# Transposes of P by DMA, x by plain loads with casts on VectorE, and Wout loaded in halves, in a transformer block

**Profile.** How to read it: one execution, slowest core, us unless ns; L and a number is a source line. 1 busy time by engine, 2 the same in 40 slices (tenths; PEclk the granted TensorE clock), 3 DMA queues, 4 the chain that set the end, 5 groups by cost and what they waited for, 6 DMA issues and landing times.

```text
span 2309.7 us, 33359 instructions; the slowest of 8 cores (2298.9 to 2309.7 us)
## 1 busy us (share of the span) xinstructions
PE 2198.4 (95%) x12808; PEld 1178.8 (51%) x13024; DVE 872.9 (38%) x1851; ACT 682.6 (30%) x788; POOL 89.2 (4%) x101
## 2 busy tenths in 40 slices
PE   2899999999999879999999999999999999999996
PEld 1566766676667534444444444444444444444442
DVE  0155555555555645412213213223214123123556
ACT  0243434343443421241231230320330420511415
POOL 2000000000000123100000000000000000000000
PEclk9999999999999889999999999999999999999998
DMA  9613122222121464420020120110110110200413
GB/s 168 94 20 56 20 38 38 38 38 38 19 50 26 62 151 146 157 87 19 19 73 19 37 64 10 38 63 10 55 55 1 60 51 1 83 28 1 146 37 146
DMA packets 40730, 130.47 MB, mean 56 GB/s; under 512 B 4224, under 2 KB 12416, under 8 KB 35328
## 3 DMA queue, kind: packets, MB, share of 16 engines
q0 software_dynamic: 19984, 67.64, 14.0%
q1 hardware_dynamic: 20592, 60.69, 8.1%
HBM read 153.48 MB, written 16.78 MB: 74 GB/s over the span
## 4 chain that ended last, share of the span: by engine, by line
PE 94%; DMA 2%; issue 1%; DVE 1%; POOL 0%; another core or an unknown queue 0%; ACT 0%; DVEq 0%; POOLq 0%; ACTq 0%
PE ps L825 38%; PE ps L884 16%; PE ps L672 10%; PE ps L698 9%; PE ps L813 5%; PE ps L686 5%; PE ps L740 3%; PE ps L782 3%; PE ps L715 2%; PE ps L870 2%; DMA AXa<-xkv 2%; DMA wst<-wqk 0%; DVE AWa L498 0%; PE ps L799 0%
## 5 line engine op out<-in xcount | busy, mean ns | idle before, releaser
L825 PE MATMUL ps<-AZa,wst 128*128 128x512 bf16 x4014 | 881.1, 379 | 7.5 <-DVE AZa L528 3.3
L825 PEld LDWEIGHTS ps<-AZa,wst 128*128 128x128 bf16 x4096 | 400.6, 98 | 486.2 <-issue 3.3
L884 PE MATMUL ps<-AZa,AWa 128*128 128x512 bf16 x1755 | 386.0, 379 | 1.9
L430 ACT ACTIVATE gsb<-ps,gsc_s 128x512 f32<-128x512 f32 x128 | 80.9, 683 | 933.7 <-PE ps L825 933.7
L576 DVE SCALAR_TENSOR_TENSOR AWa<-ps,usc_s,gsb 128x512 bf16<-128x512 f32 x128 | 90.2, 747 | 699.8 <-PE ps L825 699.8
L884 PEld LDWEIGHTS ps<-AZa,AWa 128*128 128x128 bf16 x1792 | 175.3, 98 | 211.5
L672 PE MATMUL ps<-AXa,wst 128*128 128x512 bf16 x1006 | 235.2, 385 | 47.3 <-DMA AXa<-xkv 41.2
L698 PE MATMUL ps<-wst,AXa 128*128 128x256 bf16 x2048 | 233.4, 273 | 0.9 <-DMA wst<-wv 0.2
L698 PEld LDWEIGHTS ps<-wst,AXa 128*128 128x128 bf16 x2048 | 200.3, 98 | 30.1 <-issue 0.6
L601 DVE TENSOR_TENSOR AXa<-ps,AXa 128x512 f32<-128x512 f32 x192 | 130.5, 690 | 189.5 <-PE ps L884 167.2
L672 PEld LDWEIGHTS ps<-AXa,wst 128*128 128x128 bf16 x1024 | 101.2, 99 | 167.6 <-issue 54.0
(11 more groups left out here) (74 smaller groups left out, 1163.6 us busy)
## 6 DMA issues: line engine op xcount, KB each, us to landing
stg<-wgu SPq DMA_DIRECT2D x64, 512.0 KB, 3.6
wst<-wqk POOLq DMA_DIRECT2D x32, 512.0 KB, 6.1
stg<-wd SPq DMA_DIRECT2D x64, 256.0 KB, 2.6
AXa<-xkv POOLq DMA_DIRECT2D x16, 512.0 KB, 47.2
wst<-wv POOLq DMA_DIRECT2D x8, 1024.0 KB, 8.1
AXa<-wout POOLq DMA_DIRECT2D x8, 1024.0 KB, 31.0
AWa<-xq SPq DMA_DIRECT2D x8, 1024.0 KB, 5.5
xn<-AWa POOLq DMA_DIRECT2D x8, 1024.0 KB, 4.2
```

The source lines that it names most:

```text
L825: r = e.matmul(ps[bank + th][:], wbf[w][:, dc * 128:(dc + 1) * 128], XNT[:, dc * 1024 + th * 512: dc * 1024 + th * 512 + 512], start=(dc = ...
L884: r = e.matmul(ps[bank][:], HB[:, kk * 1024 + t * 128: kk * 1024 + t * 128 + 128], WD[:, kk * 2048 + b * 512: kk * 2048 + b * 512 + 512], ...
```

**Old kernel.**

| | us |
|---|---|
| median of 3 runs | 2313.28 |
| lowest run | 2312.98 |
| profiled execution, its own time | 2311.25 |
| span of its slowest core | 2309.7 (cores 2298.9 to 2309.7) |
| TensorE busy | 2198.4 (95% of the span) |
| VectorE busy | 872.9 (38%) |
| ScalarE busy | 682.6 (30%) |
| mean DMA rate | 56 GB/s |
| granted TensorE clock, mean | 0.984 |

**Task.**

```python
# x: (4, 2048, 2048) float32; 16 heads of 128; FFN width 8192, weights 0..255 with zero point 128
qkv = einsum('bsd,ed->bse', x, w_qkv) + b_qkv            # split into q, k, v, 16 heads
scores = einsum('bhqd,bhkd->bhqk', q, k) / sqrt(128) + causal
attn = softmax(scores)
out = einsum('bhqk,bhkd->bhqd', attn, v)                 # heads joined to (b, s, 2048)
x = layernorm(x + einsum('bsd,ed->bse', out, w_out) + b_out)
Wg, Wu, Wd = ((w - 128) * scale[:, None] for each of gate, up, down)
h = silu(einsum('bsh,ih->bsi', x, Wg)) * einsum('bsh,ih->bsi', x, Wu)
y = layernorm(x + einsum('bsi,hi->bsh', h, Wd))          # no weight or bias in the layernorms
```

**Modification.** P is transposed by DMA, from SyncE's queue, in heads 0 to 13, one transfer a step, into one of two buffers for P^T; heads 14 and 15 keep the transposes on TensorE. The values product of a step now runs one step later, at the end of the next. x is loaded in 16 plain float32 pieces from SyncE's queue through eight staging buffers, and VectorE casts each piece; the first head's K projection waits for pieces of a quarter of the model dimension. Small constants other than the bias load behind x. The projections of the last two heads are reordered so that everything that reads the first half of x's tokens ends with head 13; Wout's output columns 0 to 1023 take that half's memory then, and columns 1024 to 2047 the other half when the last projection is done in head 14.

```diff
--- before.py
+++ after.py
@@ -50,14 +50,32 @@
     return FIRST_GROUPS + HEAD_GROUPS * h + PLACE[kind, c]
 
 
-PROJ_GROUPS = group_no(NH - 2, "q", 1) + 1
+
+END = 13
+END_K0, END_K1, END_Q0 = (group_no(END, "v", c) for c in (1, 2, 3))
+END_K2, END_K3, END_Q1, END_V5, END_V6, END_V7 = range(FIRST_GROUPS + HEAD_GROUPS * (END + 1),
+                                                       FIRST_GROUPS + HEAD_GROUPS * (END + 1) + 6)
+PROJ_GROUPS = END_V7 + 1
+
+DMA_T = (END + 1) * NQT
 
 
 def groups_for_scores(h, j):
 
     if h == 0:
         return 4 * (j // 2) + 4
+    if h == NH - 1:
+        return 1 + (END_Q0 if j < 4 else END_Q1)
     return 1 + max(group_no(h - 1, "k", KC_OF[j] - 1), group_no(h - 1, "q", j // 4))
+
+
+def groups_for_values(h, j):
+
+    if h <= END:
+        return FIRST_GROUPS + HEAD_GROUPS * h
+    if h == END + 1 and j < 5:
+        return FIRST_GROUPS + HEAD_GROUPS * h
+    return 1 + (END_V5 + j - 5 if h == END + 1 else END_V7)
 
 
 def build_nc():
...
@@ -202,11 +223,13 @@
         YB = [reg(AZa, 8192 * i, 2048, F32) for i in range(4)]
         S32 = [reg(AWa, 8192 * i, 2048, F32) for i in range(2)]
         Pb2 = [reg(AWa, 16384 + 4096 * i, 2048, BF16) for i in range(2)]
-        Pt = reg(AWa, 24576, 2048, BF16)
+        Pt2 = [reg(AWa, 24576 + 4096 * i, 2048, BF16) for i in range(2)]
         xt = [reg(AWa, 8192 * i, 2048, F32) for i in range(3)]
         xnb = [reg(AWa, 24576 + 4096 * i, 2048, BF16) for i in range(2)]
         HB = reg(AWa, 16384, 8192, BF16)
         wbf = [wst[:, i * 2048:(i + 1) * 2048] for i in range(4)]
+        XS = ([reg(AWa, 8192 * i, 2048, F32) for i in range(4)]
+              + [reg(AZa, 32768 + 8192 * i, 2048, F32) for i in range(4)])
         WK = wbf[0]
         WQ = wbf[1]
         WV = wst[:, 4096:8192]
@@ -214,7 +237,21 @@
 
         @block.sync
         def _(e):
-            for dst, src in ((bqkv_s, bqkv_d), (gsc_s, gsc_d), (usc_s, usc_d),
+            def load_x(i):
+
+                tc, g = i // 4, i % 4
+                if i >= 8:
+                    e.wait_ge(x_cast, i - 7)
+                e.dma_start(XS[i % 8].rearrange("p (c t) -> p c t", c=4),
+                            xkv_d.ap()[g * 512:(g + 1) * 512, tc * 512:(tc + 1) * 512].rearrange(
+                                "(c p) t -> p c t", c=4)).then_inc(x_dma[i % 8], 16)
+
+            for i in range(4):
+                load_x(i)
+            e.dma_start(bqkv_s[:], bqkv_d.ap()).then_inc(b_dma, 16)
+            for i in range(4, 16):
+                load_x(i)
+            for dst, src in ((gsc_s, gsc_d), (usc_s, usc_d),
                              (mask_s, mask_d), (ident, ident_d)):
                 e.dma_start(dst[:], src.ap()).then_inc(c_dma, 16)
             e.dma_start(wide[:], bass.AP(bout_d, 0, [[0, 128], [1, D]])).then_inc(wide_dma, 16)
@@ -232,12 +269,21 @@
 
             load_gu(0)
             load_gu(1)
+            for n in range(DMA_T):
+                nkt = 2 * (n % NQT + 1)
+                e.wait_ge(pn_ok, n + 1)
+                if n >= 2:
+                    e.wait_ge(av_mm, n - 1)
+                e.dma_start(Pt2[n % 2][:, 0:nkt * 128].rearrange("p (m q) -> p m q", m=nkt),
+                            Pb2[n % 2][:, 0:nkt * 128], transpose=True).then_inc(pt_dma[n % 2], 16)
             for t in range(NQT):
                 if t < 2:
                     e.wait_ge(pn_ok, NH * NQT)
                 elif t == 2:
-                    e.wait_ge(pa_tr, NH * NQT)
-                    e.wait_ge(pb_tr, NH * NQT // 2)
+                    e.wait_ge(pa_tr, NH * NQT - DMA_T)
+                    e.wait_ge(pb_tr, (NH * NQT - DMA_T) // 2)
+                    for i in range(2):
+                        e.wait_ge(pt_dma[i], 16 * (DMA_T // 2))
                 else:
                     e.wait_ge(xs_dma[t % 3], 16 * (t // 3))
                     e.wait_ge(xb_ok, t - 2)
@@ -259,13 +305,6 @@
 
         @block.gpsimd
         def _(e):
-            def load_x(tc):
-                for g in range(4):
-                    e.dma_start(Xbkv[:, g * 8192:(g + 1) * 8192].rearrange(
-                                    "p (c t) -> p c t", c=4)[:, :, tc * 512:(tc + 1) * 512],
-                                xkv_d.ap()[g * 512:(g + 1) * 512, tc * 512:(tc + 1) * 512].rearrange(
-                                    "(c p) t -> p c t", c=4)).then_inc(x_dma[tc], 16)
-
             def load_wk(h):
                 e.dma_start(WK, wqk_d.ap()[16 + h].rearrange("p c f -> p (c f)")).then_inc(wk_dma, 16)
 
@@ -276,11 +315,8 @@
                 e.dma_start(WV, wv_d.ap()[g].rearrange("p c f -> p (c f)")).then_inc(wv_dma, 16)
 
             load_wk(0)
-            load_x(0)
             load_wv(0)
             load_wq(0)
-            for tc in range(1, 4):
-                load_x(tc)
             e.wait_ge(pj_mm, FIRST_GROUPS)
             load_wk(1)
             load_wq(1)
@@ -296,10 +332,14 @@
                     e.wait_ge(pj_mm, group_no(h, "v", 3) + 1)
                     e.wait_ge(wv_dma, 16 * (h // 2 + 2))
                     load_wv(h // 2 + 2)
-            e.wait_ge(pj_mm, group_no(NH - 2, "q", 1) + 1)
-            for i in range(8):
-                e.dma_start(WoT[:, i * 4096:(i + 1) * 4096].rearrange("p (a o) -> p a o", a=2),
-                            wout_d.ap()[2 * i:2 * i + 2].rearrange("a p o -> p a o")).then_inc(wo_dma[i], 16)
+            for half in range(2):
+
+                e.wait_ge(pj_mm, PROJ_GROUPS if half else END_Q0 + 1)
+                for i in range(8):
+                    e.dma_start(WoT[:, i * 4096:(i + 1) * 4096].rearrange(
+                                    "p (a o) -> p a o", a=2)[:, :, half * 1024:(half + 1) * 1024],
+                                wout_d.ap()[2 * i:2 * i + 2, :, half * 1024:(half + 1) * 1024].rearrange(
+                                    "a p o -> p a o")).then_inc(wo_dma[8 * half + i], 16)
             e.wait_ge(wide_dma, 16)
             for t in range(NQT):
                 e.wait_ge(xq_dma[t % 3], 16 * (t // 3 + 1))
@@ -330,7 +370,6 @@
 
         @block.scalar
         def _(e):
-            e.wait_ge(c_dma, 16 * 5)
             e.wait_ge(set_ok, 1)
             def evict_k(n, h, c):
                 e.wait_ge(pj_mm, n + 1)
@@ -368,11 +407,12 @@
                     n = NQT * h + j
                     if n + 1 < NH * NQT:
                         exp(n + 1)
-                    if j >= 4:
-                        e.wait_ge(pb_tr, 4 * h + j - 3)
-                        e.activation(Pt[:, 1024:256 * (j + 1)], PTb[:, 0:256 * (j - 3)],
+                    if n >= DMA_T and j >= 4:
+                        m = n - DMA_T
+                        e.wait_ge(pb_tr, 4 * (m // 8) + j - 3)
+                        e.activation(Pt2[n % 2][:, 1024:256 * (j + 1)], PTb[:, 0:256 * (j - 3)],
                                      AF.Identity).then_inc(ptb_cp, 1)
-                    if h + 1 < NH:
+                    if h <= END:
                         if j == 0:
                             evict_k(group_no(h, "k", 0), h + 1, 0)
                         elif j == 1:
@@ -384,14 +424,34 @@
                         elif j == 4:
...
             def gate_cast(ic):
                 e.wait_ge(gu_dma[ic % 2], 16 * (ic // 2 + 1))
@@ -411,6 +471,7 @@
                 e.activation(WD[:, (ic % 8) * 2048:(ic % 8 + 1) * 2048], stg[ic % 2][:],
                              AF.Identity, bias=c128[:]).then_inc(wd_cast, 1)
 
+            e.wait_ge(c_dma, 16 * 4)
             gate_cast(0)
             gate_cast(1)
             for t in range(NQT):
@@ -459,12 +520,14 @@
         def _(e):
             e.memset(c128[:], -128.0)
             e.memset(c_eps[:], 1e-5)
-            e.wait_ge(c_dma, 16 * 5)
+            e.wait_ge(b_dma, 16)
             e.tensor_scalar_mul(bqs[:], bqkv_s[:, 0:16], QK_SCALE)
             e.drain().then_inc(set_ok, 1)
             def scores(n):
                 j = n % NQT
                 s = n % 2
+                if n >= 2:
+                    e.wait_ge(pn_ok, n - 1)
                 for kc in range(KC_OF[j]):
                     c = s_count(n // NQT, j, kc)
                     nn = min(512, 256 * (j + 1) - kc * 512)
@@ -495,8 +558,24 @@
                 L = 256 * (n % NQT + 1)
                 s = n % 2
                 e.wait_ge(rv_ok, n + 1)
+                if 2 <= n < DMA_T + 2:
+                    e.wait_ge(pt_dma[s], 16 * (n // 2))
                 e.tensor_scalar_mul(Pb2[s][:, 0:L], S32[s][:, 0:L], rvec[:, s:s + 1]).then_inc(pn_ok, 1)
 
+            def evict_o(g):
+
+                h = g // 2
+                e.wait_ge(av_mm, 4 * g + 4)
+                e.tensor_scalar_add(Oattn[:, g * 512:(g + 1) * 512], ps[5][:],
+                                    bqkv_s[:, 32 + h:33 + h]).then_inc(o_cp, 1)
+
+            for i in range(16):
+                e.wait_ge(x_dma[i % 8], 16 * (i // 8 + 1))
+                e.tensor_copy(Xbkv[:, (i % 4) * 8192:(i % 4 + 1) * 8192].rearrange(
```

(176 more changed lines are left out.)

**Predicted.** The prediction took TensorE to bound the kernel, with 94% of the chain of waits its work. Gains of 77 + 12 + 8 + 12 = 109 us, less about 6 us for late transfers, gave 2210 us, range 2172 to 2290.

**After the run.** The edit saved 2.7% of the run time.

| | before | after |
|---|---|---|
| median, us | 2313.37 | 2251.02 |
| lowest run, us | 2312.98 | 2249.44 |
| profiled execution, us | 2311.25 | 2250.08 |
| TensorE busy in the span, us | 2198.4 | 2150.4 |
| VectorE busy, us | 872.9 | 840.3 |

The ratio is 0.9729 (95% interval 0.9707 to 0.9751): 62 us faster, where 103 were forecast. Ratios here leave out executions in which one die ran at a lower clock.

A forecast was written before the change was run, and what follows sets the result against it.

The forecast's parts named there:

- the transposes at 76 ns each: Heads 0 to 13: 1008 transposes of P leave TensorE at 76 ns each, taking 77 us off the path.
- the waits for the normalised P: Values product a step later: most of the 16.1 us in which transposes waited for normalised P goes, taken as 12 us.
- the start gain 8 us: Start: work begins after a quarter token block and x no longer queues behind small constants, 8 us gained.
- the end gain 12 us: End: Wout in halves removes a 7.3 us wait, projections moved into head 14 fill gaps there; 12 us gained.
- about 6 us lost in steps in which a transfer is late: Deduction from the 109 us sum: about 6 us for steps in which a transfer is late.
- transposes at 40 GB/s or less that pace each head: Fourteen heads: at 40 GB/s, 59 us of transposes pace each, 6 us longer; ends near 2380 us; slower by over 2%: 0.14.

**Why the prediction was right in its direction and its range, and which terms were off.**

The main cause of the gain is that 1008 transposes of P left TensorE, which has no idle time in heads 1 to 13. With them put back on TensorE and all else as changed, the kernel took 2294 us instead of 2251, and heads 1 to 13 took 606.1 us, exactly as in the kernel before. The other two parts are smaller: with x's old cast loads the kernel took 2258.5 us, 7.4 more, and with Wout's first half loaded late 2260.9 us, 9.9 more. Together, 43 + 7 + 10 make 60 of the 62 us. The intervals of the last two whole times touch that of the changed kernel (each reaches 4 to 5 us either way), so these two rest on the stages: on every core the first scores came at 92.5 to 95.1 us with the old loads, against 83.6 to 86.1, and the output projection took 119.7 to 126.6 us with the late half, against 116.

The forecast was 2210 us, a gain of 103. The direction and the mechanism, less work on a full TensorE, were right. The sum was 41 us too good, with every term off on the same side, and the measured time lies inside the range of 2172 to 2290 because that reached 80 us above the sum. Its terms:

- The forecast had the transposes at 76 ns each, so that 77 us leave the path. This is the step with the largest miss. The 76 ns were 87.7 us of busy time divided by 1150 transposes, but busy time counts the tail of each run of records, which the next matmul overlaps. From start to start a transpose takes 56 ns. With each of the 1008 issued twice in the kernel before, the time rose by 56.0 us. The term was 21 us too large.
- It had the waits for the normalised P shrink by 12 us, since the values product moves a step later. That is wrong. In the kernel before, the transposes wait for nothing in heads 1 to 13; by core, 13.3 to 13.9 us of their waits stand in heads 14 and 15, where the transposes stay on TensorE. There they grew, to 17.6 to 19.4 us. A total over the whole span was credited to heads that had no part in it.
- It had the start gain 8 us. The size held (7.4 us), one of its two reasons did not. x did land 7 to 8 us sooner, with other loads of 2.48 MB now behind it; but work does not begin after a quarter of a token block: the first matmul starts 2.8 us later than before, since VectorE waits 31.0 us for the bias ahead of its first cast. The working of this term was loose: it had the casts land 165 GB/s, where the row it names shows 146 (from 60 to 80 us), and 21 MB at twice 165 take 64 us, not 70 to 80. At twice 146 they take 72, and x was there after 72 to 75.
- It had the end gain 12 us, from the wait for Wout and from projections that fill gaps in head 14. The end gained 5.7 us. The output projection gave 8.0: in the kernel before, TensorE waited 3.2 to 9.4 us for Wout there, by core, and on all cores but one the clock then fell to 1.2 GHz for 3.4 to 10.2 us; in the changed kernel there is no such wait and all cores take 116 us. The last heads gave nothing: heads 14 and 15 took 74.8 us instead of 72.9, and 0.4 us more was lost behind them. With all transposes on TensorE they took 74.2 us and the waits for P had grown alike (17.5 to 19.4 us), so the loss comes with the new order of the projections or the later values product; which of the two was not run.
- It had about 6 us lost in steps in which a transfer is late. It was 10 us in heads 1 to 13. They take 563.7 us, where 606.1 less 936 x 56 ns would be 553.7. The 1 MB load of the V weights, in every second head, fills the DMA engines just when the 64 KB transpose of a head's first step is due; that one then lands after 9.6 us instead of 2.9, and TensorE waits up to 3.0 us at a time and 5 to 10 us in all, by core, with 3.4 us at 1.2 GHz behind some of these waits on five of the eight cores. With those loads cut to a sixteenth (the results of heads 4 to 15 are then not the reference's) the waits went and the thirteen heads took 553.8 us.
- The way that was named in which the change could end slower, transposes at 40 GB/s or less that pace each head, did not happen. A 128 KB transpose takes 2.4 us from issue to landing on free engines and a 512 KB one 4.3, so 393 KB more cost 1.9 us, about 200 GB/s. Head time is still set by TensorE. The price named for that way was too low: it took a head to be 53 us, where the trace of the kernel before has 46.6, so 59 us of transfers a head would have cost 12 us each and not 6.

Head 0 gained 3.5 us, where its 72 transposes at 56 ns make 4.0. TensorE waits there for the K weights of the next head 4.7 to 7.0 us by core, where it waited 2.3 to 5.2 before, and 1.2 GHz was granted for 6.8 to 10.2 us right behind, as before.

**What to carry to other kernels.**

Work taken off a full TensorE is worth its distance from start to start in a run of like matmuls, not the busy time of its group, which is too high by a third for short runs of 128 columns. Read a wait's place in time before crediting it to a stage. Where a change moves an instruction to a later step, put the marks between stages at work that did not move. And when an engine's work is moved to DMA, look for the largest other transfer that falls due at the same moment: here the mean load of the DMA engines was about half, and the loss came from one 1 MB load beside one 64 KB transfer.

**What the runs showed of the hardware that was not expected.**

- A DMA transpose within SBUF of 128x2048 bfloat16 (512 KB) took 4.3 us from issue to landing, and 128x512 took 2.4, at 256 B a packet (136960 packets under 512 B in the kernel). The DMA engines' share in the heads rose from 0.20 to 0.54.
- TensorE's waits for Wout, in all on a core, and the clock behind them: 3.3 and 3.7 us left it at 2.4 GHz, 3.2 and 3.8 us were followed by 3.4 and 6.8 us at 1.2 GHz, and 6.4 us by 10.2 us. With that last one the output projection took 10.8 us more, 4.4 us on top of the waits. In the heads, on one core, a wait of 2.57 us for a transpose was followed by 3.4 us at 1.2 GHz, and one of 3.01 us was not.
- Doubling the transposes in a TensorE with no idle time made heads 1 to 13 longer by 52.2 us for 936 more of 55.8 ns, 52.2 us; nothing of it was hidden or amplified.
